# A column tile in every group of both convolution passes, with byte addresses in the registers

**Profile.** How to read it: one execution, slowest core, us unless ns; L and a number is a source line. 1 busy time by engine, 2 the same in 40 slices (tenths; PEclk the granted TensorE clock), 3 DMA queues, 4 the chain that set the end, 5 groups by cost and what they waited for, 6 DMA issues and landing times.

```text
span 5898.0 us, 107243 instructions
## 1 busy us (share of the span) xinstructions
PE 2881.7 (49%) x15680; PEld 2618.7 (44%) x15681; DVE 3081.0 (52%) x15584; ACT 1876.9 (32%) x13351; POOL 4322.1 (73%) x4612
## 2 busy tenths in 40 slices
PE   4444444444444444444444444486555555555555
PEld 4333333333333343333333334365555555555555
DVE  5566666666666376666666666634333333333333
ACT  3544333344433444444444444411111111111111
POOL 2677777777777677777777777757777777777776
PEclk9656666555555555555555555568877888777777
DMA  2211111111111111111111111133332333333332
GB/s 43 46 29 30 30 29 29 30 30 30 30 29 29 28 28 31 31 31 31 31 31 31 31 31 31 31 98 94 85 86 85 86 85 86 85 85 86 85 86 78
DMA packets 281164, 297.88 MB, mean 51 GB/s; under 512 B 131968, under 2 KB 183112, under 8 KB 280220
## 3 DMA queue, kind: packets, MB, share of 16 engines
q0 software_dynamic: 143840, 198.80, 13.8%
q1 hardware_dynamic: 135504, 93.23, 5.7%
q10 hardware_dynamic: 1168, 0.30, 0.0%
HBM read 267.94 MB, written 24.07 MB: 50 GB/s over the span
## 4 chain that ended last, share of the span: by engine, by line
POOL 72%; issue 24%; DVE 1%; DVEq 1%; PE 1%; POOLq 1%; DMA 0%; SPq 0%; ACT 0%; ACTq 0%
POOL gath L508 72%; DVEq L359 1%; POOLq L514 0%; PE ps_z L1167 0%; DVE onehot L587 0%; DMA conv_table<-t_sb 0%; PE ps_a L1194 0%; DVE onehot_t L647 0%; POOLq L515 0%; PE ps_z L1150 0%; DVE t_sb L707 0%; DVE hi_hot L635 0%; POOLq L275 0%; PE ps_e L1253 0%; DMA gath<-in_dst 0%
## 5 line engine op out<-in xcount | busy, mean ns | idle before, releaser
L508 POOL DMA_INDIRECT gath<-conv_table,idx x2932 | 2772.3, 946 | 942.9 <-issue 892.7
L1194 PE MATMUL ps_a<-onehot,gath 128*64 128x128 f32 x5864 | 1336.6, 421 | 1969.5 <-DMA gath<-conv_table,idx 1916.0
L1194 PEld LDWEIGHTS ps_a<-onehot,gath 128*64 128x64 f32 x5864 | 1193.6, 226 | 2070.9 <-issue 1884.2
L340 DVE COPY hidden<-acc 64x1 f32 x12416 | 1578.5, 150 | 924.5 <-issue 924.5
L508 POOL DMA_INDIRECT gath<-source_table,idx x1563 | 1519.2, 972 | 509.9 <-issue 475.8
L1005 ACT ACTIVATE hidden<-acc 64x1 f32 x12416 | 1376.2, 198 | 798.1 <-issue 798.1
L1303 PE MATMUL ps_e<-b_win,onehot_t 128*128 128x128 f32 x3126 | 664.0, 399 | 829.0 <-DVE onehot_t L865 829.0
L1303 PEld LDWEIGHTS ps_e<-b_win,onehot_t 128*128 128x128 f32 x3126 | 619.1, 304 | 866.1 <-issue 470.4
L877 DVE TENSOR_TENSOR hidden<-ps_e,gath 128x1024 f32<-128x1024 f32 x196 | 239.3, 1221 | 1264.3 <-DMA gath<-source_table,idx 1248.4
L714 DVE TENSOR_TENSOR onehot<-ps_a,rel_col 128x1024 f32<-128x1024 f32 x588 | 715.4, 1217 | 137.2 <-issue 131.6
L1093 ACT ACTIVATE hidden<-hidden 128x1024 f32<-128x1024 f32 x196 | 206.6, 1054 | 1696.6 <-DVE hidden L877 1696.6
(11 more groups left out here) (130 smaller groups left out, 1177.1 us busy)
## 6 DMA issues: line engine op xcount, KB each, us to landing
rel_bc<-relative_targets_bf SPq DMA_DIRECT2D x196, 256.0 KB
gath<-conv_table,idx POOLq DMA_INDIRECT x2932, 2.4
gath<-source_table,idx POOLq DMA_INDIRECT x1563, 2.5
b_win<-target_table SPq DMA_DIRECT2D x196, 64.0 KB
source_table<-onehot_t SPq DMA_DIRECT2D x25, 256.0 KB, 2.4
target_table<-hidden SPq DMA_DIRECT2D x25, 256.0 KB, 2.4
conv_table<-t_sb SPq DMA_DIRECT2D x5, 640.0 KB, 7.9
conv_table<-t_sb SPq DMA_DIRECT2D x25, 128.0 KB
```

The lines of the kernel that those rows point to most:

```text
L340: last = copy(cols[:, b, first + j:first + j + 1], u_cols[:, bass.ds(node, 1)])
L508: pool.indirect_dma_start(out=gath[:, s, c, 0:width], out_offset=None, in_=table, in_offset=bass.IndirectOffsetOnAxis(ap=idx[:, s, c:c + 1 ...
L1194: last = pe.matmul(ps_a[0:lhs.shape[1], k, 0:W], lhs, onehot[:, k, c, :], start=(c == 0), stop=(c == n - 1))
```

**Old kernel.**

- median of 3 runs: 5900.3 us (5895.19 to 5903.73)
- the profiled execution: 5900.17 us, span 5898.0 us
- GpSimd (POOL) busy: 4322.1 us, 73%
- VectorE (DVE) busy: 3081.0 us, 52%
- TensorE (PE) busy: 2881.7 us, 49%
- ScalarE (ACT) busy: 1876.9 us, 32%
- chain that ended last: POOL 72%, issue 24%

**Computes.**

```python
def gcn_conv(x, edge_index, W, b, n):        # twice, with relu after each
    src, dst = edges + self loops
    deg  = segment_sum(ones, dst)
    dinv = rsqrt(deg)
    h    = x @ W                              # 64 x 64
    return segment_sum(h[src] * (dinv[src] * dinv[dst])[:, None], dst) + b

h = relu(layernorm(x));  x = x + relu(conv2(relu(conv1(h))))
h = relu(layernorm(x))
e = relu(concat(h[src], h[dst]) @ W1 + b1) @ W2 + b2      # 128 -> 128 -> 64
x = x + segment_sum(e, dst) / max(count, 1)
```

**Modification.** Every group but the last has a column tile, so that GpSimd gathers 7 tiles of each. ScalarE writes the source numbers once as 16-bit byte addresses (4 x node + the table's address in SBUF) into a row in HBM; one DMA brings those of four groups. The registers are loaded from them, and a copy uses the register as its address, with four bytes for a column. For that the transposed table lies in the lower 64 partitions and `acc` below 64 KB; the sums of the convolutions lie in the upper 64, with second copies of the weights there. VectorE copies 48 columns of a tile and ScalarE 80, three groups ahead.

```diff
-COL_TILE = GT - 1
-COL_SLOTS = (1, 3, 5, 7)
+COL_FIRST = (7, 7, 7, 7, 7, 7, 7, 7)
+COL_MOST = 2
 COL_BUFS = 4
-BY_DVE = P // 2
+COL_AHEAD = 3
+HALF = SLOTS // 2
+BY_DVE = 48
+VALUES = 32
...
-        u_cols = acc[D:2 * D, :]
-        cols = hidden[D:2 * D, 0, 0:COL_BUFS, :]
-        col_idx = hidden[0:1, 1, 0:2, :].bitcast(I32)
+        u_cols, sums, h_cols = acc[0:D, :], acc[D:2 * D, :], acc[D:2 * D, :]
+        u_bytes = u_cols.bitcast(U8)
+        U_BASE = nc.lookup_mloc(acc).addr
+        assert U_BASE + 4 * NP <= 1 << 16
+        cols = hidden[0:D, 0, :, :].rearrange("p (b t) e -> p b t e", t=COL_MOST)
...
-        def load_values(eng, row):
+        def load_addresses(eng, row):
+
             _, values = nc.values_load_multi_w_load_instructions(
-                row, engines=[eng.engine], min_val=0, max_val=N - 1,
+                row, engines=[eng.engine], min_val=U_BASE, max_val=U_BASE + 4 * (N - 1),
                 skip_runtime_bounds_check_because="sources are nodes, at most N - 1")
-            return values
...
+            return [nc.s_assert_within(v - U_BASE, 0, 4 * (N - 1), skip_runtime_bounds_check_because=
+                                       "sources are nodes, at most N - 1") for v in values]
...
-            for j, node in enumerate(load_values(eng, col_idx[0:1, k, first:first + n])):
-                last = copy(cols[:, b, first + j:first + j + 1], u_cols[:, bass.ds(node, 1)])
...
+            for t in range(COL_FIRST[s] - (GT - COL_MOST), COL_MOST):
+                out = cols[:, column_buffer(p, s, COL_BUFS), t, :].bitcast(U8)
+                for e in range(first, end, VALUES):
+                    row = col_idx[0:1, half % 2, s % HALF, t, e:min(e + VALUES, end)]
+                    for j, node in enumerate(load_addresses(eng, row)):
+                        last = copy(out[:, 4 * (e + j):4 * (e + j) + 4], u_bytes[:, bass.ds(node, 4)])
+            last.then_inc(copied, 1)
...
+            act.activation(addr_rows[0:R, :], src_i[0:R, :], ACT.Copy, scale=4.0, bias=float(U_BASE)
+                           ).then_inc(src_ready, 1)
```

More of the change, by code:

```diff
@@ L7 @@
 BF16 = mybir.dt.bfloat16
+U8 = mybir.dt.uint8
+U16 = mybir.dt.uint16
 I32 = mybir.dt.int32
@@ L62, in gnn_program @@
     assert DSTEPS % 2 == 1 and 2 * DSTEPS < NB
-    COLS_EACH = len([g for g in range(G - 1) if g % SLOTS in COL_SLOTS])
+    HALVES = -(-(G - 1) // HALF)
     assert AHEAD < N // CN and CB * H == 512 and MAIN + SLOTS < G
-    assert COL_SLOTS == tuple(range(1, SLOTS, 2)) and (G - 1) % 2 == 1 and COL_BUFS == len(COL_SLOTS)
+    assert COL_AHEAD < COL_BUFS and COL_MOST * D == H and min(COL_FIRST) >= GT - COL_MOST and G % HALF == 0
     u_tab = {p: nc.dram_tensor(f"{p}_table", (NP, D), F32, kind="Internal").ap() for p in CONVS}
@@ L72, in gnn_program @@
     base_row = nc.dram_tensor("group_bases", (G,), I32, kind="Internal").ap()
+    addr_row = nc.dram_tensor("column_addresses", (G, GE), U16, kind="Internal").ap()
     extra_row = nc.dram_tensor("group_extra_windows", (G,), F32, kind="Internal").ap()
@@ L77, in tiles, with has_columns, column_use, index_half @@
         return LAST_TILES if isinstance(g, int) and g == G - 1 else GT
-    def has_columns(p, g, s):
-        return p in CONVS and s in COL_SLOTS and not (isinstance(g, int) and g >= G - 1)
+    def has_columns(p, g):
+        return p in CONVS and not (isinstance(g, int) and g >= G - 1)
     def pool_tiles(p, g, s):
-        return COL_TILE if has_columns(p, g, s) else tiles(g)
+        return COL_FIRST[s] if has_columns(p, g) else tiles(g)
     def pool_count(p, g, s):
-        each = 16 * (COL_TILE if p in CONVS and s in COL_SLOTS else GT)
+        each = 16 * (COL_FIRST[s] if p in CONVS else GT)
         return uses(g, s, SLOTS) * each + 16 * pool_tiles(p, g, s)
[L92 to L100, removed]
+    def column_use(p, g):
+        return CONVS.index(p) * (G - 1) + g
     def column_buffer(p, s, n):
-        return (CONVS.index(p) * COLS_EACH + COL_SLOTS.index(s)) % n
+        return (CONVS.index(p) * (G - 1) + s) % n
+    def index_half(p, s):
+        return CONVS.index(p) * HALVES + s // HALF
     def uses(g, s, ring):
@@ L115, in sem @@
             return ctx.enter_context(nc.semaphore(name))
+        acc = sb("acc", [P, NP])
         x_sb = sb("x_sb", [P, NB, D])
         t_sb = sb("t_sb", [P, NB, D])
-        acc = sb("acc", [P, NP])
         gath = sb("gath", [P, SLOTS, GT, H])
@@ L149, in gnn_program @@
         b_rows = hidden[:, :, 0:CB, :]
-        u_cols = acc[D:2 * D, :]
-        cols = hidden[D:2 * D, 0, 0:COL_BUFS, :]
-        col_idx = hidden[0:1, 1, 0:2, :].bitcast(I32)
-        col_rows = b_win[:, :, 0:D]
+        u_cols, sums, h_cols = acc[0:D, :], acc[D:2 * D, :], acc[D:2 * D, :]
[3 more added lines that the diff above has]
+        cols = hidden[0:D, 0, :, :].rearrange("p (b t) e -> p b t e", t=COL_MOST)
+        col_idx = hidden[0:1, 1, :, :].rearrange("a c f -> a (c f)").bitcast(U16).rearrange(
+            "a (h s t e) -> a h s t e", h=2, s=HALF, t=COL_MOST)
+        col_rows = b_win[:, :, :].rearrange("p k (t d) -> p k t d", d=D)
+        addr_rows = acc[:, 0:RE // 2].bitcast(U16)
         sweep_rel = hidden[:, 1, :, :].rearrange("p c f -> p (c f)")
@@ L172, in gnn_program @@
             "cnt", "root", "dinv", "rcnt", "total", "spread", "var", "std", "rstd", "shift"))
-        w1_sb, w2_sb = sb("w1_sb", [D, D]), sb("w2_sb", [D, D])
-        wab_sb, wself_sb = sb("wab_sb", [D, 2, H]), sb("wself_sb", [D, H])
+        w1_sb, w2_sb = sb("w1_sb", [2 * D, D]), sb("w2_sb", [2 * D, D])
+        wab_sb, wself_sb = sb("wab_sb", [2 * D, 2, H]), sb("wself_sb", [2 * D, H])
         ew2_sb = sb("ew2_sb", [H, D])
@@ L182, in gnn_program @@
         ps_iota = ps_a[:, :, W:2 * W]
+        ps_sums = ps_a[D:2 * D, :, 0:W]
         dst_loaded, src_loaded, x_zeroed, weights_loaded = (sem(n) for n in (
@@ L333, in copy_columns @@
[L333 to L337, removed]
-            eng.sem_inc(any_turn, 1)
-            for j, node in enumerate(load_values(eng, col_idx[0:1, k, first:first + n])):
-                last = copy(cols[:, b, first + j:first + j + 1], u_cols[:, bass.ds(node, 1)])
-            if whole:
-                last.then_inc(copied, 1)
@@ L344, in column_steps @@
[L344 to L348, removed]
-            def step(g, s):
[L351 to L355, removed]
+            return [nc.s_assert_within(v - U_BASE, 0, 4 * (N - 1), skip_runtime_bounds_check_because=
+                                       "sources are nodes, at most N - 1") for v in values]
@@ new lines, in copy_columns @@
+        def copy_columns(eng, copy, p, g, s, first, end, copied):
+            half = index_half(p, s)
+            eng.wait_ge(col_idx_loaded[half % 2], (half // 2 + uses(g, s, SLOTS)) * 16 + 16)
+            eng.wait_ge(cols_turned, column_use(p, g) + 1)
+            eng.sem_inc(any_turn, 1)
+            for t in range(COL_FIRST[s] - (GT - COL_MOST), COL_MOST):
[5 more added lines that the diff above has]
+            last.then_inc(copied, 1)
@@ L356, in column_steps @@
+        def column_steps(eng, copy, p, first, end, copied):
+            for g in range(COL_AHEAD):
+                copy_columns(eng, copy, p, g, g, first, end, copied)
+            def step(g, s):
+                if has_columns(p, g + COL_AHEAD):
+                    copy_columns(eng, copy, p, g + COL_AHEAD, (s + COL_AHEAD) % SLOTS, first, end, copied)
             return step
@@ L404, in _ @@
             sp.dma_start(rel_row_b.rearrange("(r k) e -> r (k e)", k=2), rel_rows_b[0:R, :]).then_inc(rel_stored, 16)
+            sp.wait_ge(src_ready, 2)
+            sp.dma_start(addr_row.rearrange("(r k) e -> r (k e)", k=2), addr_rows[0:R, :]).then_inc(rel_stored, 16)
             for c in range(0, CHUNKS, TABLE_PIECE):
@@ L415, in load_columns @@
             def load_columns(p):
+                consumed = CONVS.index(p) * (G - 1)
+                if consumed:
+                    sp.wait_ge(cols_by_dve, consumed + HALF + 1)
+                    sp.wait_ge(cols_by_act, consumed + HALF + 1)
                 def body(g, s):
-                    if not has_columns(p, g, s):
+                    if s % HALF:
                         return
[L419 to L423, removed]
+                    half = index_half(p, s) % 2
+                    sp.wait_ge(cols_by_dve, g + consumed + 1)
+                    sp.wait_ge(cols_by_act, g + consumed + 1)
+                    sp.dma_start(col_idx[0:1, half], addr_row[bass.ds(g, HALF), (GT - COL_MOST) * P:].rearrange(
+                        "s (t e) -> s t e", t=COL_MOST).unsqueeze(0)).then_inc(col_idx_loaded[half], 16)
                 return body
+            sp.wait_ge(rel_stored, 48)
             for_groups(sp, load_columns("conv1"), {SLOTS - 1: lambda c, g: store_table(c, 0)})
@@ L442, in store_sources @@
                     store_source(c, c % 2, a_stored[when][c % 2])
```

(127 more changed lines are left out.)

**Estimate beforehand.** GpSimd's gathers bounded both convolution passes at 9.37 us a group; ScalarE's copies (4.9 us), three loads, tile copy and waits would make about 10.3 us, adding some 380 us over 390 groups: 6280 us, range 5660 to 6650.

**Outcome.** Change in run time: +85.7%.

| | before | after |
|---|---|---|
| median | 5902.0 us | 10957.7 us |
| runs | 4 (5895.2 to 5904.7) | 4 (10956.7 to 10960.6) |
| GpSimd busy | 4322.1 us, 73% | 4128.4 us, 38% |
| ScalarE busy | 1876.9 us, 32% | 3601.5 us, 33% |
| VectorE busy | 3081.0 us, 52% | 2996.6 us, 27% |

The changed kernel is slower by a ratio of 1.857, 95% interval 1.8538 to 1.8602.

The account below looks back on a forecast made before the run.

Parts of the forecast that it names:

- the side: Whole kernel: slower than before, chance 0.55, against faster 0.40 and same 0.05.
- The gathers bound the convolution passes before, and the change takes away half a gather for a group: Both convolution passes: GpSimd's gathers set 9.37 us a group; 98 fewer in each pass leave 8.75 us, 240 us saved at most.
- ScalarE becomes the bound: Convolution passes: ScalarE's copies, loads and waits for a group need 10.3 us, more than GpSimd's 8.75 us.
- The change takes away the arithmetic, not the loads: ScalarE's column copies: 0.046 us of register arithmetic goes from each 0.107 us copy, while 32 values still load in 1.96 us.
- 1.96 + 1.96 + about 1.1 us of loads for a group: ScalarE's three register loads for a group, of 32, 32 and 16 values, priced from the kernel before.
- The way to the other side: 16-bit loads or closer copies cut a ScalarE column from 0.12 to 0.10 us, giving 5660 us; faster had chance 0.40.
- 10.3 us for a group and 6280 us: Convolution passes: a group goes from 9.37 to about 10.3 us, so 390 groups add some 380 us.
- A copy was forecast at 61 ns: ScalarE's column copies: 0.061 us each without register arithmetic, 4.9 us for 80 columns.
- the forecast's slower case: ScalarE: arithmetic was hidden behind copies, so a copy keeps 0.107 us, a group needs 14 us, towards 7700 us, outside the range.
- VectorE just below GpSimd's 8.75 us: VectorE's work for a group: 48 copies 3.3 us, loads 3.2, one-hot 1.22, small work about 1, together 8.7 us.

**Why the prediction had the side right and the size wrong.**

- **The gathers bound the convolution passes before, and the change takes away half a gather for a group.** Right: 2932 gathers became 2736, each still 0.94 us with 0.30 us of issue. Nothing of this saving reached the end, since the gathers were no longer what the pass waited for.
- **ScalarE becomes the bound.** Right: in the changed kernel TensorE waits 4597 us for ScalarE's column tiles. It holds without the long loads too: with only the addresses widened to 32 bits, 71% of the chain of waits between 1100 and 2100 us are ScalarE's copies, and the kernel is still slower than before the change. So the side was right for the forecast reason, though most of the loss has another.
- **"The change takes away the arithmetic, not the loads": 1.96 + 1.96 + about 1.1 us of loads for a group.** This is the step that failed, and the main cause of the outcome. The prediction priced the new loads by rows of loads of 32-bit values, but the change also makes the loaded values 16-bit. A ScalarE load of 32 of them takes 6.68 us, not 1.96 us: 209 ns a value, not 61 ns. ScalarE's loads of a group come to 16.7 us, and the group to 21.9 us (22.5 us in the second pass, from 871 gathers between 6000 and 8800 us) against 9.4 us before. 390 groups times 12.5 us are about 4900 of the 5056 us lost. Two runs show the cause from both sides. The changed kernel with only its addresses widened to 32 bits took 6366.7 us, with 1.95 us for a load of 32. The kernel before with only its loads narrowed to 16 bits took 7424.0 us against 5896.6 us, with 6.71 us for a load. Why a 2-byte value costs more than a 4-byte one, no run shows.
- **The way to the other side was "16-bit loads" that cost less.** The width was named, with the wrong sign, and no row of the kernel before had a 16-bit load to tell it. The range of 5660 to 6650 us had no room for a load that is three times as long, so the whole outcome fell outside it.
- **10.3 us for a group and 6280 us, had the loads cost what was forecast.** With 32-bit addresses the group took 10.3 us in the first pass and 10.6 us in the second (948 and 924 gathers in 1400 us) and the kernel 6366.7 us. (By its own parts the forecast adds 0.93 us for each of 390 groups, 363 us and not 380; that changes little.) The agreement is partly luck, for its parts were not the forecast ones. A copy was forecast at 61 ns, what is left of 107 ns without the arithmetic. The engine takes 95 ns for each ((3.15 - 0.19) / 31), so 80 copies take about 7.7 us, not 4.9 us. That is nearer to the forecast's slower case, a copy at 107 ns and 14 us for a group, which added copies and loads up. But ScalarE's sequencer was ahead of its engine here: in the changed kernel it starts the next load 2.1 us after the last one ended, with 32 copies sent in between that take the engine 3.15 us. So part of a load passes while copies still drain. Of about 5 us of loads some 2 us remain as waits: in the run with 32-bit addresses ScalarE waits 197.7 us ahead of copies in the 97 groups between 1100 and 2100 us. The two errors nearly cancel.
- **ScalarE as the bound, VectorE just below GpSimd's 8.75 us.** With 32-bit addresses and 8 columns moved from ScalarE to VectorE the group fell from 10.3 to 9.56 us in the first pass, from 10.6 to 9.85 us in the second, and the kernel from 6366.7 to 6051.7 us. So the split of 48 and 80 costs 315 us beside that of 56 and 72. Even with the better split the kernel is 160 us slower than before the change, and the groups show most of it: against 9.37 us before, 195 groups lose 0.19 us each and 195 lose 0.48 us, 130 us together. The second pass loses more, where ScalarE also prepares rows for the edge network, 0.41 us of work for a group. The chain of waits is ScalarE's copies still (71.3% between 600 and 2000 us, 68.4% between 2400 and 3800 us). Whether a further split reaches GpSimd's 8.75 us was not tried.

The waits of ScalarE in the run with 32-bit addresses, 1100 to 2100 us (us in total, times, longest):

```profile
ACT hidden L1033 <- issue: 197.7, 193, 2.1
ACT b_win L1040 <- issue: 18.5, 12, 1.6
```

**What to carry to other kernels.**

An engine with a small busy share can still be the bound: ScalarE was in the changed kernel, busy for 33% of the span and for 295 of the 800 us between 300 and 1100 us. Its register loads, 16.7 of the 21.9 us of a group, are in no busy time; they showed as 5.6 to 6.8 us of "issue" ahead of each run of 32 copies, with their durations of 6.67 to 6.69 us in the ACTq rows, so read these rows beside the busy time. When a change alters the type of what is loaded into registers, do not price the load by its old duration: with the type alone changed, the load of 32 values went from 1.96 to 6.71 us, and a kernel with that one type changed was what measured it. Before work is doubled on an engine, sum its loads and its instructions for one step of the loop, each by itself. In the three runs where ScalarE was the bound a group took more than the larger sum and less than both together: with 32-bit addresses 10.3 us, from 4.9 us of loads and 7.7 us of copies; with 56 columns on VectorE 9.56 us, from 4.5 us (1.96 + 1.96 + 0.54 us, the last for 8 values) and 6.9 us; in the changed kernel 21.9 us, from 16.7 and 7.7 us.

**What the runs showed of the hardware that was not expected.**

- ScalarE's register loads took longer with more values, and at 2 bytes a value 3.3 to 3.4 times as long as at 4 bytes: 6.68 us for 32 and 3.36 us for 16 at 2 bytes, 1.95 and 1.01 us at 4 bytes. VectorE's took 7.12 and 3.58 us against 2.10 and 1.10 us, 3.3 to 3.4 times as well.
- ScalarE's copies of 64x4 bytes, without register arithmetic in between, ran at a pace that the engine set, not its sequencer, which was 1.1 us ahead of the engine after 32 copies (2027.8 against 2028.9 us): the copies are 189 ns long and start every 95 ns, an overlap of 94 ns; before, with 46 ns of arithmetic for each, they started every 107 ns.
- VectorE gained more from the same step: its copies started every 126 ns before and every 73 ns after ((2.43 to 2.47 less 0.16 to 0.18) / 31).
